# Summing the last two adjacency columns into the linear layer's output, with the square as the stationary operand

## The edit

For the squares of columns 14 and 15 the operands change places and the order of the two products is turned round: (A x1) W becomes A (x1 W). `weighted` works out x1 W of the two column blocks first (with a column of ones for the degree), `linear` opens a row's accumulation in PSUM with the sums of the other columns times W, and `last_sum` adds each of the row's last squares onto it. The square is now stationary (64 columns at a time) and x1 W moving (65 columns), 32 matmuls for a square instead of 4. The adds of these squares into `nb_t` fall away. The first three rows' squares of column 14 run ahead of x1 of the last row; the neighbour product of step 254 moves behind the support of step 255. Seven banks instead of four hold the linear layer's output.

```diff
+AHEAD = 3
+
+LAST = ([(i, NB - 2) for i in range(AHEAD)] + [(i, NB - 1) for i in range(AHEAD)]
+        + [(i, c) for i in range(AHEAD, NB) for c in (NB - 2, NB - 1) if not i == c + 1])
...
-        z_bank = [sc[1], sc[2], acc_sup, acc_nb]
+        z_bank = [*sc, acc_again, acc_sup, acc_nb]
...
             def again(n):
-                for at in SUMS[n]:
...
-                    for t in range(T):
-                        o = D * (t % 2)
-                        mm = pe.matmul(again_acc(n)[o:o + D, :], with_one(j * T + t), ring[:, slot(place), t, :],
-                                       start=at == SUMS[n][0] and t < 2, stop=at == SUMS[n][-1] and t >= 2)
-                    mm.then_inc(m["again_done"], 1)
...
+            def weighted(i):
+
+                pe.wait_ge(m["xt_ready"], i + 1)
+                for k in range(T // 2):
+                    for o in (0, D):
+                        c = T * D + k * 2 * D
+                        mm = pe.matmul(misc[o:o + D, c:c + 2 * D], x1_t[:, k, o:o + D], w_lin[:, 3 * D + 1:5 * D + 1],
+                                       start=True, stop=True)
+                mm.then_inc(m["xw_ready"], 1)
+
             def linear(i):
...
                 for t in range(T):
                     for o in (0, D):
-                        mm = pe.matmul(z_of(i)[o:o + D, t, :], nb_t[:, i, t * P + o:t * P + o + D],
-                                       w_lin[:, 2 * D:3 * D + 1], start=True, stop=True)
-                mm.then_inc(m["z_ready"], 1)
+                        pe.matmul(z_of(i)[o:o + D, t, :], nb_t[:, i, t * P + o:t * P + o + D],
+                                  w_lin[:, 2 * D:3 * D + 1], start=t == 0, stop=False)
+
+            def last_sum(n):
+
+                i, j = AGAIN[n]
+                place = PLACE["again", n]
+                pe.wait_ge(slot_landed[slot(place)], landed(place))
+                pe.wait_ge(m["xw_saved"], j - NB + 3)
+                if j == NB - 1:
+                    pe.wait_ge(m["xw_ones"], 1)
+                for t in range(T):
+                    for r in range(T):
+                        for o in (0, D):
+                            c = r * P + o
+                            mm = pe.matmul(z_of(i)[o:o + D, r, :], ring[:, slot(place), t, c:c + D],
+                                           xw[j - NB + 2][:, t, :], start=False, stop=j == NB - 1 and t == r == T - 1)
+                mm.then_inc(m["again_done"], 1)
...
             support(STEPS - 1)
+            neighbours(STEPS - 2)
+            fold_support(NB - 1)
             neighbours(STEPS - 1)
-
-            last = len(SUMS) - NB
-            again(FIRST_TAIL)
-            fold_support(NB - 1)
-            for n in range(FIRST_TAIL + 1, last):
-                again(n)
-            turn_x1(NB - 1)
-            again(last)
-            self_linear(NB - 1)
-            again(last + 1)
-            for i in range(2, NB):
-                again(last + i)
-                linear(i - 2)
-            linear(NB - 2)
-            linear(NB - 1)
+            for i in range(AHEAD):
+                linear(i)
+                if i == AHEAD - 1:
+                    turn_x1(NB - 1)
+                last_sum(FIRST_TAIL + i)
+            weighted(NB - 1)
+            linear(AHEAD)
+            for n in range(FIRST_TAIL + AHEAD, len(AGAIN)):
+                if n == FIRST_TAIL + AHEAD + 1:
+                    self_linear(NB - 1)
+                i, j = AGAIN[n]
+                if i > AHEAD and (j == NB - 2 or i == NB - 1):
+                    linear(i)
+                last_sum(n)
...
             def scale_linear(i):
-                dve.wait_ge(m["z_ready"], i + 1)
+                dve.wait_ge(m["again_done"], AGAIN.index((i, NB - 1)) + 1)
...
-            for g in range(len(GROUPS) + 2):
-                if g >= 2:
-                    root(g - 2)
+            for g in range(len(GROUPS) + 3):
                 if g < len(GROUPS):
                     unit_scale(g)
+                if g >= 3:
+                    root(g - 3)
```

More of the change, by code:

```diff
@@ L72, in second_reads @@
 def second_reads():
-    beside = [[] for _ in range(STEPS + 1)]
-    rest = []
+    beside = [[] for _ in range(STEPS)]
     for c in range(NB - 2):
@@ L79, in second_reads @@
             s = at_row_turn(c, 8, 15, 10, 8) + (i * NB + NB - 1) // count
[L80 to L97, removed]
+            beside[s].append((i, c))
+    return beside
+BESIDE = second_reads()
+AHEAD = 3
+LAST = ([(i, NB - 2) for i in range(AHEAD)] + [(i, NB - 1) for i in range(AHEAD)]
+        + [(i, c) for i in range(AHEAD, NB) for c in (NB - 2, NB - 1) if not i == c + 1])
+AGAIN = [sq for some in BESIDE for sq in some] + LAST
+AGAIN_BEFORE = [sum(len(some) for some in BESIDE[:s]) for s in range(STEPS + 1)]
+FIRST_TAIL = AGAIN_BEFORE[STEPS]
 LOADS = []
@@ L104 @@
 PLACE = {use: n for n, use in enumerate(LOADS)}
-LAST_ADD = {}
-for _n, _some in enumerate(SUMS):
-    LAST_ADD[AGAIN[_some[0]][0]] = _n
+LAST_ADD = {i: n for n, (i, _) in enumerate(AGAIN[:FIRST_TAIL])}
 def two_layers(nc, adj_sq, x_nat, x_t, w_t, wqk_t, w1_rows, scalars, out):
@@ L131, in two_layers @@
         fold = sb("fold", [P, D])
-        w_rows = sb("w1_rows_sb", [P, 2, 3 * D + 1])
-        w_lin = sb("w1_folded", [P, 3 * D + 1])
+        w_lin = sb("w1_folded", [P, 5 * D + 1])
         x_in = sb("x_of_row", [P, 2, T * D])
@@ L150, in two_layers @@
             sup_t_ready fold_ready sup_saved nb_saved x1_ready ones_set first_zeroed
-            xt_turned xt_ready self_added u_ready u_saved
-            z_ready zz_ready r_part r_ready rn_ready y_ready ve_ready rstd_ready out_ready
+            xt_turned xt_ready self_added u_ready u_saved xw_ready xw_saved xw_ones
+            zz_ready r_part r_ready rn_ready y_ready ve_ready rstd_ready out_ready
             last_norm last_norm_root last_spread last_spread_root out_stored tail_chain""".split()
@@ L176, in two_layers @@
         x1_t = sb("x1_turned", [P, T // 2, P])
-        wa = sb("work_a", [P, T, D])
-        wb = sb("work_b", [P, T, D])
-        wc = sb("work_c", [P, T, D])
+        work = sb("work", [P, 3 * T * D])
+        wa, wb, wc = (work[:, k * T * D:(k + 1) * T * D].rearrange("p (t d) -> p t d", d=D) for k in range(3))
+        w_rows = work[:, 0:2 * (5 * D + 1)].rearrange("p (a c) -> p a c", a=2)
+        xw = [sb("x1_weighted", [P, T, D + 1])[:, :, :],
+              work[:, 0:T * (D + 1)].rearrange("p (t d) -> p t d", d=D + 1)]
         rc = sb("row_scalars", [P, 8, T])
@@ L264, in spread @@
             return a.unsqueeze(2).to_broadcast([P, T, D])
-        again_bank = [acc_again, sc[0], sc[3]]
-        z_bank = [sc[1], sc[2], acc_sup, acc_nb]
[L270 to L275, removed]
+        z_bank = [*sc, acc_again, acc_sup, acc_nb]
         def z_of(i):
-            return z_bank[i % 4][:, 0:T * (D + 1)].rearrange("p (t d) -> p t d", d=D + 1)
+            return z_bank[i % 7][:, 0:T * (D + 1)].rearrange("p (t d) -> p t d", d=D + 1)
         block = ctx.enter_context(nc.Block())
@@ L413, in again @@
             def again(n):
-                for at in SUMS[n]:
[L415 to L420, removed]
-                    for t in range(T):
-                        o = D * (t % 2)
-                        mm = pe.matmul(again_acc(n)[o:o + D, :], with_one(j * T + t), ring[:, slot(place), t, :],
-                                       start=at == SUMS[n][0] and t < 2, stop=at == SUMS[n][-1] and t >= 2)
-                    mm.then_inc(m["again_done"], 1)
+                i, j = AGAIN[n]
+                place = PLACE["again", n]
+                pe.wait_ge(m["x1_ready"], j + 1)
+                pe.wait_ge(slot_landed[slot(place)], landed(place))
+                if n >= 1:
+                    pe.wait_ge(m["again_added"], n)
+                for t in range(T):
+                    o = D * (t % 2)
+                    mm = pe.matmul(acc_again[o:o + D, :], with_one(j * T + t), ring[:, slot(place), t, :],
+                                   start=t < 2, stop=t >= 2)
+                mm.then_inc(m["again_done"], 1)
             def fold_support(i):
@@ L451, in self_linear @@
                 pe.wait_ge(m["xt_ready"], i + 1)
+                if i == NB - 1:
+                    pe.wait_ge(m["xw_saved"], 2)
                 for k in range(T // 2):
@@ L456, in self_linear @@
                 mm.then_inc(m["u_ready"], 1)
-            def linear(i):
[L459 to L462, removed]
+            def weighted(i):
[6 more added lines that the diff above has]
+                mm.then_inc(m["xw_ready"], 1)
@@ L463, in linear @@
+            def linear(i):
+                if i in LAST_ADD:
+                    pe.wait_ge(m["again_added"], LAST_ADD[i] + 1)
+                pe.wait_ge(m["self_added"], i + 1)
+                if i == 4:
+                    pe.wait_ge(m["again_added"], FIRST_TAIL)
+                if i == 6:
                     pe.wait_ge(m["nb_saved"], NB - 2)
-                if i >= 4:
```

(44 more changed lines are left out.)

## What the kernel has to compute

```python
# first layer: h, q, k from lorentz_linear(x)
att = adj * sigmoid((2 + 2 * (qm @ k.T)) / att_scale + att_bias)
support = att @ h
x1 = layernorm(x + support / sqrt(|inner(support)|))
# second layer (W is 128 x 64)
deg = clip(sum(adj, axis=1) + 1, 1)
h_neigh = (adj @ x1 + x1) / deg
out = relu(concat([x1, h_neigh]) @ W + b)
x2 = layernorm(x1 + out / norm(out))
```

## The kernel as it stood

| what | before |
|---|---|
| median of 3 runs | 1453.9 us (1453.35 to 1454.65) |
| the profiled execution: its time / its span | 1452.98 us / 1451.2 us |
| TensorE (PE) busy | 1405.7 us, 97% |
| VectorE (DVE) busy | 872.3 us, 60% |
| ScalarE (ACT) busy | 843.1 us, 58% |
| GpSimd (POOL) busy | 313.6 us, 22% |
| read from HBM | 416.57 MB, 289 GB/s over the span |

### Profiler output for the unedited kernel

One profiled execution on the slowest core, in us unless ns is written; L12 is line 12 of the kernel. 1 busy time (PEld: TensorE's weight loads), 2 busy tenths in 40 slices (PEclk: granted clock), 3 DMA queues, 4 the chain that ended last, 5 costly groups with the idle time before them and its releaser, 6 DMA issues.

```text
span 1451.2 us, 25222 instructions
## 1 busy us (share of the span) xinstructions
PE 1405.7 (97%) x9728; PEld 687.2 (47%) x9728; DVE 872.3 (60%) x1568; ACT 843.1 (58%) x1537; POOL 313.6 (22%) x728
## 2 busy tenths in 40 slices
PE   5999999999999999999999999999999999999993
PEld 4545355555454544454444444444444444444441
DVE  4887776767575656564655545555555455445477
ACT  4988786766665656564645545445454344444277
POOL 5444133303020203030300203003020030030057
PEclk8999999999999999999999999999999999999997
DMA  9666686969687868695867868777787777777793
GB/s 312 254 211 228 242 286 240 373 257 356 254 330 282 302 268 343 258 376 216 368 243 306 330 241 362 266 294 302 287 321 288 273 315 298 307 299 284 275 421 117
DMA packets 61998, 420.31 MB, mean 290 GB/s; under 512 B 7090, under 2 KB 11379, under 8 KB 11509
## 3 DMA queue, kind: packets, MB, share of 16 engines
q1 hardware_dynamic: 61878, 418.69, 75.2%
HBM read 416.57 MB, written 2.10 MB: 289 GB/s over the span
## 4 chain that ended last, share of the span: by engine, by line
PE 93%; DVE 3%; ACT 1%; POOLq 1%; issue 1%; POOL 0%; DMA 0%; SPq 0%; DVEq 0%
PE bank L395 30%; PE bank L333 16%; PE bank L336 15%; PE bank L423 14%; PE bank L409 14%; PE bank L371 1%; DVE h L846 1%; POOLq L934 1%; PE bank L382 1%; PE bank L435 1%; DVE neighbour_t L784 1%; PE bank L360 0%; PE bank L454 0%; PE bank L447 0%; PE bank L352 0%
## 5 line engine op out<-in xcount | busy, mean ns | idle before, releaser
L596 ACT ACTIVATE bank<-bank,score_constants 128x512 f32<-128x512 f32 x1024 | 710.8, 750 | 526.6 <-PE bank L336 524.6
L707 DVE TENSOR_TENSOR product<-bank,adjacency_ring 128x512 f32<-128x512 f32 x1024 | 665.9, 688 | 268.2 <-ACT bank L596 265.6
L395 PE MATMUL bank<-product,h 128*64 128x512 f32 x2048 | 488.0, 592 | 0.0
L333 PE MATMUL bank<-q_stack,k_stack 128*64 128x512 f16 x2048 | 417.5, 381 | 4.8 <-DVE product L707 4.3
L336 PE MATMUL bank<-q_row_swapped,k_stack 128*64 128x512 f16 x2048 | 416.0, 380 | 0.0
L423 PE MATMUL bank<-adjacency_ring,one_and_x 128*64 128x512 f32 x1096 | 259.0, 592 | 0.0
L784 DVE TENSOR_TENSOR neighbour_t<-bank,neighbour_t 128x512 f32<-128x512 f32 x130 | 89.5, 690 | 263.9 <-PE bank L423 263.9
L395 PEld LDWEIGHTS bank<-product,h 128*64 128x64 f32 x2048 | 167.1, 137 | 168.2 <-issue 136.4
L409 PE MATMUL bank<-adjacency_ring,one_and_x 128*64 128x512 f32 x952 | 227.2, 592 | 0.0
L333 PEld LDWEIGHTS bank<-q_stack,k_stack 128*64 128x64 f16 x2048 | 140.0, 110 | 134.2 <-issue 53.4
L956 POOL TENSOR_TENSOR work_a<-support_nat 128x256 f32<-128x256 f32 x15 | 9.2, 613 | 873.1 <-ACT support_nat L555 873.1
(11 more groups left out here) (131 smaller groups left out, 623.4 us busy)
## 6 DMA issues: line engine op xcount, KB each, us to landing
adjacency_ring<-adj_sq SPq DMA_DIRECT2D x393, 1024.0 KB, 6.8
x_of_row<-x_nat SPq DMA_DIRECT2D x16, 128.0 KB, 4.4
x<-product SPq DMA_DIRECT2D x16, 128.0 KB, 2.0
neighbour_t<-x_t SPq DMA_DIRECT2D x1, 1560.0 KB
neighbour_t<-x_t SPq DMA_DIRECT2D x2, 260.0 KB
w_rows_sb<-w_rows SPq DMA_DIRECT2D x1, 193.0 KB, 12.6
w_folded<-wqk_t SPq DMA_DIRECT2D x1, 32.5 KB
w_folded<-w_t SPq DMA_DIRECT2D x1, 16.2 KB
```

Source lines behind the costliest of these rows:

```text
L333: pe.matmul(to[o:o + D, :], kst[:, c + o:c + o + D], q1[:, i * S:(i + 1) * S], start=True, stop=False)
L395: mm = pe.matmul(sup_bank(s)[o:o + D, :], h[:, j * T + t, :], prod[s % 2][:, t, :], start=first and t < 2, stop=last and t >= 2)
L596: act.activation(of[:, :], of[:, :], ACT.Sigmoid, bias=cst[:, 6:7], scale=cst[:, 5:6]).then_inc(att_ready[t], 1)
L707: dve.tensor_tensor(prod[s % 2][:, t, :], score_bank(s, t)[:, :], ring[:, slot(n), t, :], ALU.mult)\
```

## Timing with the edit

The edit cost 1.2% of the run time.

The changed kernel takes 1470.96 us (median of 4 runs, 1469.65 to 1472.65) against 1453.79 us for the kernel before: ratio 1.0119, 95% interval 1.0107 to 1.0132. It is 17.2 us slower; 6.1 us faster was forecast. Its profiled execution has a span of 1468.0 us, before 1451.2 us.

The account below looks back on a forecast made before the run. TensorE was to set the pace to the tail's end, transfers just ahead: 1372.9 us after three squares, 1431.5 after 28 more, last scaling near 1432.9 instead of 1439.0, chain unchanged. Gain 6.1 of 1453.9 us: 1447.8 us, range 1441.5 to 1456.

Parts of the forecast that it names:

- That a row would cost TensorE 4.2 us: In the tail, two squares and a linear product (2 x 1.88 + 0.46) make 4.2 us of TensorE a row.
- forecast to be saturated until about 1421 us: In the tail, the transfers stay saturated until about 1421 us, just ahead of TensorE, which sets the pace.
- The rival that the prediction named for a slower kernel: Late squares: a sustained stream needs 37 ns a pass, 2.4 us a square, about 1463 us; chance of slower 0.18.
- That a square would take 1.88 us: Late squares: 64 passes of 65 columns at 29 ns take 1.88 us, before 1.72; 31 squares 58.3 us, before 53.3.
- the forecast wait of 1 us for the last x1: After the fold, TensorE waits about 1 us for the last x1 before its turn.
- The terms that the sum names up to there: From the fold near 1361.7 us: neighbour product (1.7), three linear products, three squares, wait and turn, to 1372.9 us.
- That VectorE would be relieved: In the tail, 24 adds leave VectorE, busy 30.45 of 32 us before from 1404 to 1436 us.
- The 3.3 us a row left to it: In the tail, VectorE keeps about 3.3 us of work for a row, against TensorE's 4.2 us.
- That 6.1 us would be won: Whole kernel: the last scaling ends near 1432.9 instead of 1439.0 us, a gain of 6.1 of 1453.9 us.
- the stretch of 28 squares: After 1372.9 us, 28 squares (52.6), 12 linear products (5.5) and a small product (0.4) bring TensorE to 1431.5 us.
- The chain from the last scaling to the end: After VectorE's last scaling, the row's remaining chain stays at 12.2 us to the end.

## Looking back

### Why the prediction was wrong

**The measured loss.** TensorE stops and waits for its own code. The change turns the 8 passes (matmul instructions) of each of the last 31 squares into 64, each with its own weight load, 128 instructions in all. The queue that loads TensorE's code brings them in packets of 16 KB, some 255 instructions each, and in the changed kernel the stops lie 126 to 127 passes apart, or two or three times that: about 254 instructions with their weight loads. TensorE runs through such a block in 3.7 us (127 x 29 ns). While the squares' transfers keep the DMA engines 0.91 to 0.96 busy, the 1449 passes of the windows from 1376 to 1436 us took 60 us, about 5.3 us for 127. Most of the difference is idle time: 11 stops, 15.4 us in all, and every one ends 1.3 to 1.5 us after a packet of code has landed. With the last 21 transfers taken away, the same instructions ran with one stop of 0.2 us and the kernel took 1450.7 us, 20.3 us less; with these transfers kept but landing where nobody reads, it took 1471.9 us again with 17.4 us of stops. So it is that the transfers run, not that a square is late. In the two profiled executions the last square starts 18.5 us earlier without the transfers (1432.0 instead of 1450.5): 15.2 us of it are the stops and 1.4 us a lower clock after one of them (below); the rest is by estimate the restart, about 0.2 us at a stop, since a single pass takes 0.22 us in the timeline and one behind another 29 ns. The Trainium skill, "Runtime: NRT & Kernel Launch", section "Instruction fetch mechanics", says that code comes in 16 KiB blocks of 256 instructions through a DMA queue of the sequencer, and that crossing a block is mostly hidden. The trace agrees with the block's size (255 a packet); with the DMA engines saturated it disagrees on the cost, up to 2.9 us in one stop.

**That a row would cost TensorE 4.2 us** was the step that failed. It counted the columns of two squares and a linear product (2 x 1.88 + 0.46) and put the loading of the instructions at nothing, so TensorE was to run to the end without a gap. It did set the pace, as forecast. But while the transfers ran it waited for code: from 1386.56 to 1434.69 us eight rows took 6.0 us each, and a row took 4.2 only when the transfers were over (1441.17 to 1445.39); each of these starts is a row's linear product:

```profile
1386.56 0.22 PE L471 MATMUL bank<-w_folded,neighbour_t 128*64 128x65 f32 x1
...
1434.69 0.63 PE L471 MATMUL bank<-w_folded,neighbour_t 128*64 128x65 f32 x15
...
1441.17 0.67 PE L471 MATMUL bank<-w_folded,neighbour_t 128*64 128x65 f32 x16
...
1445.39 0.22 PE L471 MATMUL bank<-w_folded,neighbour_t 128*64 128x65 f32 x1
```

The stops also drew out the transfers that cause them. A buffer is loaded again only when its square is done (from 1376 us on the queue waited 46.9 us for TensorE's squares), so the DMA engines, forecast to be saturated until about 1421 us, were so until 1434 (0.97 busy from 1430 to 1434).

The rival that the prediction named for a slower kernel (four times as many instructions a square beside saturated transfers, 37 ns a pass, 1463 us) had the circumstances and not the mechanism: 64 passes for 8 are eight times as many, the passes stayed at 29 ns, and TensorE stopped between blocks of code.

**That a square would take 1.88 us** held: 1.87 us, stops left out, and the forecast wait of 1 us for the last x1 was 0.92. The terms that the sum names up to there come to 1371.9 us, not to the stated 1372.9; the missing 1 us fits the second product x1 W and a fourth linear product (0.9 us together), which TensorE also does there.

**That VectorE would be relieved** held: from 1404 to 1436 us it is busy 16.0 us instead of 30.45. (The 3.3 us a row left to it were a little high: its eight operations of a row are 3.0 us busy in the trace before.) The kernel gains nothing by it, since VectorE now waits for TensorE's squares, 40.6 us in 15 waits:

```profile
DVE degree L879 <- PE bank L486: 40.6, 15, 6.5
```

**That 6.1 us would be won** was too high even without the stops: with the late transfers taken away, 3.2 us were won. There VectorE's last scaling ended at 1436.0 us and not at the forecast 1432.9. About 1.3 us of that stand ahead of the squares: the fold of the last row's support ended near 1363.0 us instead of 1361.7. Two costs lie there that the forecast did not name. The first product x1 W takes TensorE 0.44 us before the last step (1338.16 to 1338.60 us in the changed kernel). And the neighbour product moved behind the next support product had filled TensorE's wait for the last `product`; without it TensorE idled 0.66 us, in the changed kernel as in that run:

```profile
1358.81 1.94 PE L384 MATMUL bank<-product,h 128*64 128x512 f32 x8 [0.66 <-DVE product L742]
```

Most of the rest is the stretch of 28 squares, 59.4 us from 1374.45 to 1433.9 instead of 58.5, and the last scaling, which followed 2.1 us behind it instead of 1.4. The chain from the last scaling to the end, taken over at 12.2 us, took 13.4 there (1436.0 to 1449.4) and 13.5 in the changed kernel (1454.5 to 1468.0). VectorE waits 1.0 and 1.7 us for GpSimd in it, whose order of work the change also turned round; whether that order costs the 1.2 us was not tried.

**What a stop costs besides itself.** After the stop of 2.87 us at 1392 the granted clock was 0.58 of full for the next 3.4 us, mostly the level of 1.2 GHz, and 62 passes took 3.4 us instead of about 2.0:

```profile
1395.17 0.39 PE L471 MATMUL bank<-w_folded,neighbour_t 128*64 128x65 f32 x6 [2.87 <-issue]
...
1395.40 3.37 PE L486 MATMUL bank<-x_weighted,adjacency_ring 128*64 128x65 f32 x62
```

```profile
1395.20:1398.60 3.40, 3.40 (x73) 3.40 (x74) 0.00 (x0) 1.55 (x6) 2.56 (x5) 0.58 0.97 407
```

**What stays open.** Beside the transfers a packet of code begins later, by 4.1 us for the one that ended the first stop, and then takes no longer than without them. The traces do not show what it waits for before it begins, nor what happens in the 1.3 to 1.5 us between its landing and TensorE's next pass. A smaller share of the transfers was not tried.

### What to carry to other kernels

When a change trades few long matmuls for many short ones, count instructions per microsecond beside columns per microsecond: here 254 instructions in 3.7 us were too many while transfers saturated the DMA engines, and ran freely once those were idle. Stops that the profile puts down to "issue", in the middle of a run of matmuls and always at the same instructions, are the sign; a packet of code that lands shortly before each stop ends (here 1.3 to 1.5 us) confirms it, and a run with the transfers landing unread tells such stops from late data. So a dense stream of short matmuls is better placed where the DMA engines have room.

### What had not been expected of the hardware

- With some 16 us more work in TensorE (84 columns a pass instead of 65) the kernel took only 3.6 us more, 1474.6 us, and its stops fell from 15.4 to 9.1 us: work that fits into the wait for code costs little.
- A float32 pass with 128 stationary columns and 65 moving ones took 112 to 115 ns; two of 64 stationary columns, for the two halves of the output's partitions, took 58 ns together. With 128 columns the kernel took 1505.6 us.
- The first stop came only after 373 passes, nearly three blocks, of the dense stream, 13 us into it, although the DMA engines were saturated almost from its start (share 1.00 from 1365 to 1376 us). Two packets of code had landed meanwhile, at 1363.79 and 1371.49 us; the next began when TensorE had already stopped.
- A packet of code takes about 1 us beside saturated transfers, no longer than without them. What the transfers delay is its beginning.
